# First attention layer of a two-layer kernel: maxima turned into rows by TensorE instead of by DRAM, second batch projected before the first scores

## The chip, the cores and the metric

The kernel runs on one core of one Trainium2 chip. The metric is the device time of one execution in microseconds (us). Of the kernel before, three executions were timed, and one more was recorded by the hardware profiler.

## What is computed

The reference is a network of two layers over x (4 batches of 512 tokens, 256 channels); each layer is a cross-attention and a feed-forward part, each added to x. Only the cross-attention of the first layer is touched by the change:

```
xq = layernorm(x) ;  q = xq @ Wq  (16 heads of 16) ;  k, v = split(ctx @ Wkv)
scores = q . k / sqrt(16) ;  masked keys get -1e9
attn = softmax(scores) ;  out = attn . v ;  out * x_mask @ Wo
```

After it follow a mixture of 8 experts (top 2), a second attention, and a feed-forward part with fake quantisation. Neither the source nor the order of these later stages is changed.

## The kernel before

`attention_l0` (from L177) works on 16 groups: a group i is one batch (i // 4) and four heads. In the trace this stage ends at about 376 us, where the layernorm statistics of the next stage begin.

**Precision by rows.** A score has to be exact to float32, but the matmul takes float32r operands. So q and k are each split into a high and a low part, and the products high*high, high*low and low*high are taken in one matmul by stacking the parts along the contraction: rows 0 to 15 hold one copy, the next 32 both parts. Four more rows are added: two (R_MASK) give the mask, two (R_MAX) give minus the row's maximum, as high and low part. Two heads lie in one tile, at partitions 0 and 64 (HALF).

**Two passes over the scores.** `fill(i, s)` (L464) computes scores with queries on the partitions, 16 of them per group, and DVE's `maximum` (L633) takes the maximum of each row of 512. `s2(i, c, p)` (L477) computes the scores again with keys on the partitions, now with the maxima subtracted by the two extra rows of `qs`, so that ACT's exponential (L575) needs no further operand. `pv(i, c)` (L489) multiplies with v. The maxima come out of DVE as a column per 128 queries and are needed as a row of 512 queries.

**The trip by DRAM before.** POOL splits the 16 columns of maxima of a group into high and low part (`split_max`, L356), DVE transposes them in blocks of 32 (`turn_max`, L640), SP stores them in a scratch tensor in DRAM and, once that store has landed, loads them back as rows of `qs` (`put_max`, L287). The first `s2` of a group waits for these rows (L483).

**Order of the main loop.** It is written out by hand and the same on all engines. In step (i, c), TensorE runs, in this order (L511 to L527): a fill of group i+2; after the first exponential of the step, `s2` of the next step, first pair; a second fill; after the second exponential, the second pair; a third fill; `pv(i, c)`; in the first eight groups at c = 0 and 2 one projection of batch 2 or 3; in some groups at c = 1 and 3 half of a batch's output; a fourth fill. Fills, projections and outputs are numbered items that share three banks of PSUM in turn; `take` waits until DVE has read the item three numbers back. ACT runs two exponentials of 128x1024 per step and nothing else in this loop (L577 to L580). DVE takes the four maxima, and after the first maximum of a group divides and transposes the result of the group before (`normalise`, L646); `pv(i, 0)` waits for the first part of this.

**The ramp before.** Batch 0 is projected, its q and k go through DRAM to be laid out by head (`store_q`, `load`), the maxima of group 0 are taken, batch 1 is projected, the maxima of group 1 are taken, and the loop begins. DVE's layernorm of batches 1 to 3 runs ahead of the maxima of group 0 (L678). ctxT of batches 1 to 3, the rest of the mask and wo are loaded by ACT's queue behind the splits of batch 0 (L560 to L564).

```
L483            pe.wait_ge(max_in[n], (i // NBUF + 1) * MAX_IN)
L577  for i in range(NGRP0):
L578      for c in range(TPB):
L579          exps(i, c, 0)
L580          exps(i, c, 1)
```

## Time and profile before

| | |
|---|---|
| median of 3 executions | 1482.98 us (1479.09 to 1483.75) |
| the profiled execution | 1481.97 us, its span 1480.2 us |
| mean granted TensorE clock of the span | 0.884 |
| bytes moved by DMA over the span | 123.65 MB, 84 GB/s |
| first attention layer | about 0 to 376 us of the span |

PE is TensorE's matmuls, PEld its weight loads, DVE VectorE, ACT ScalarE, POOL GpSimd, SP SyncE (here only a queue of DMAs). The granted clock is 1.00 at 2.4 GHz and 0.50 at 1.2 GHz. An entry such as "[4.34 <-DMA qs<-max_scr]" behind an instruction says that its engine stood idle for 4.34 us before it, and what ended that.

### The profile page before, as it was taken

The page shows a single profiled execution, that of the slowest core. Times are in us where ns is not written, and L with a number is a line of the kernel's source. Part 1 is how long each engine was busy: PE and PEld are TensorE (multiplying, and loading weights), DVE is VectorE, ACT ScalarE, POOL GpSimd, SP SyncE. Part 2 cuts the span into 40 slices and gives each one's busy share as a digit, 9 for nine tenths or more (in the row PEclk, how much of TensorE's full clock was granted, in tenths as well). Part 3 has the DMA queues.
Part 4 walks back from the last instruction along what each step waited for, and adds up shares of the span by engine and source line. Part 5 has one row for each costly group of instructions (what it writes and reads, how often), then busy time and mean ns, then how long its engine had stood idle before and what let it go on. Part 6 is the DMA issues. An engine that isn't in the chain of part 4 may idle for free. (4 is left out here: it accounts for less than half of the span.)

```text
span 1480.2 us, 20177 instructions
## 1 busy us (share of the span) xinstructions
PE 1186.3 (80%) x7234; PEld 865.2 (58%) x7234; DVE 829.8 (56%) x1762; ACT 586.2 (40%) x1270; POOL 152.6 (10%) x210
## 2 busy tenths in 40 slices
PE   3388898898613999999977899998998997399047
PEld 2133343343612999999965567776776765387036
DVE  6568776673472111111106887787787676647961
ACT  1034443444101333333324564565465454048540
POOL 4030201000054000000024100000000000000000
PEclk9589899688655999999988999999999999799569
DMA  5442313221854656565512100000000000200001
GB/s 171 150 98 78 104 52 98 85 73 37 263 210 163 205 209 209 178 231 198 177 50 72 36 1 2 15 1 1 1 1 2 0 2 1 106 0 0 0 0 57
DMA packets 60929, 123.65 MB, mean 84 GB/s; under 512 B 10177, under 2 KB 30785, under 8 KB 60705
## 3 DMA queue, kind: packets, MB, share of 16 engines
q1 hardware_dynamic: 49776, 94.83, 19.5%
q0 software_dynamic: 9136, 23.61, 5.2%
q10 hardware_dynamic: 1920, 3.93, 0.8%
q8 instruction: 60, 0.98, 0.3%
q14 instruction: 37, 0.30, 0.1%
HBM read 92.46 MB, written 29.88 MB: 83 GB/s over the span
## 5 line engine op out<-in xcount | busy, mean ns | idle before, releaser
L638 DVE TENSOR_REDUCE nmax<-psum 128x1 f32<-128x512 f32 x256 | 159.8, 679 | 46.7 <-PE psum L474 46.6
L575 ACT ACTIVATE probs<-psum 128x1024 f32<-128x1024 f32 x128 | 124.6, 1022 | 153.5 <-PE psum L485 153.5
L1073 ACT ACTIVATE hidT<-psum,b1T 128x128 f32<-128x128 f32 x312 | 89.2, 369 | 179.2 <-PE psum L1037 179.1
L1094 DVE TENSOR_TENSOR y<-psum,b 128x256 f32<-128x256 f32 x39 | 16.6, 425 | 243.4 <-PE psum L1048 243.4
L1037 PE MATMUL psum<-xT,w 128*128 128x128 f32 x1248 | 147.8, 277 | 0.0
L1037 PEld LDWEIGHTS psum<-xT,w 128*128 128x128 f32 x1248 | 144.7, 194 | 0.1
L474 PE MATMUL psum<-ks,qs 50*128 50x512 f32 x256 | 110.3, 562 | 39.0 <-DMA ks<-k_scr 28.7
L1048 PE MATMUL psum<-w_all,hidT 128*128 x624 | 141.0, 379 | 0.0
L1379 ACT ACTIVATE pr<-psum,nmax 128x256 f32<-128x256 f32 (+1 forms) x256 | 132.7, 531 | 7.3 <-DVE nmax L1470 3.8
L1048 PEld LDWEIGHTS psum<-w_all,hidT 128*128 128x128 f32 x624 | 115.7, 190 | 14.1
L474 PEld LDWEIGHTS psum<-ks,qs 50*128 50x128 f32 x256 | 45.2, 217 | 128.3 <-DVE nmax L638 73.6
L1308 PE MATMUL psum<-ident,pr 128*128 128x128 f32 x640 | 95.4, 280 | 23.9 <-DVE pr L1484 16.1
L1386 ACT ACTIVATE prT<-psum 128x768 f32<-128x768 f32 x64 | 45.1, 705 | 161.4 <-PE psum L1308 161.4
L1308 PEld LDWEIGHTS psum<-ident,pr 128*128 128x128 f32 x640 | 72.2, 141 | 61.6 <-issue 30.3
L1470 DVE TENSOR_REDUCE nmax<-psum 128x2 f32<-128x512 f32 (+1 forms) x128 | 99.0, 815 | 0.0
L1636 PE MATMUL psum<-wdT,gate 128*128 128x256 f32 x192 | 43.3, 390 | 60.6 <-ACT gate L1690 60.6
L1322 PE MATMUL psum<-prT,v 128*64 128x128 f32 x1280 | 87.9, 281 | 3.4 <-ACT prT L1386 3.4
L1484 DVE TENSOR_SCALAR pr<-pr,inv 128x256 f32<-128x256 f32 (+1 forms) x256 | 87.5, 384 | 4.5
L494 PE MATMUL psum<-probs,vaug 128*32 128x512 f32 x512 | 81.2, 711 | 10.8 <-DVE turned L651 9.9
L1296 PE MATMUL psum<-kT,qT 64*128 64x384 f32 (+1 forms) x512 | 88.2, 464 | 0.7 <-ACT qT L1361 0.7
L485 PE MATMUL psum<-qs,ks 52*128 52x512 f32 x256 | 74.6, 488 | 14.5 <-DMA qs<-max_scr 13.4
L1322 PEld LDWEIGHTS psum<-prT,v 128*64 128x64 f32 x1280 | 69.2, 138 | 26.2 <-issue 19.7
(268 smaller groups left out, 1920.8 us busy)
## 6 DMA issues: line engine op xcount, KB each, us to landing
w<-in_w SPq DMA_DIRECT2D x39, 1024.0 KB, 5.1
w_all<-in_w SPq DMA_DIRECT2D x8, 1024.0 KB, 11.8
xs_scr<-zeros POOLq DMA_DIRECT2D x8, 624.0 KB, 6.9
xs<-xs_scr SPq DMA_DIRECT2D x39, 128.0 KB, 5.0
ys_scr<-y POOLq DMA_DIRECT2D x39, 128.0 KB, 2.0
ks<-k_scr SPq DMA_DIRECT2D x32, 144.0 KB
qs<-q_scr SPq DMA_DIRECT2D x32, 136.0 KB
x_tok<-in_x SPq DMA_DIRECT2D x4, 512.0 KB, 8.9
```

What stands on the lines that cost most here:

```text
L474: nc.tensor.matmul(ps, rows(qs[n], h, 0, R_MAX)[:, p, t * P:(t + 1) * P], rows(ks[n], h, 0, R_MAX)[:, p, :], start=True, stop=True).then_i ...
L575: nc.scalar.activation(probs[:, c % 2, 2 * p:2 * p + 2], psum[:, S2_FIRST + 2 * p:S2_FIRST + 2 * p + 2], ACT.Exp).then_inc(probs_ready, 1)
L638: v.tensor_reduce(nmax[:, i % NBUF, at:at + 1], got("max", i, s), AX.X, ALU.max, negate=True).then_inc(item_read, 1)
L1037: last = nc.tensor.matmul(ps_h[j % 2][:, m], w1_bufs[j % NB][:, k, m * P:(m + 1) * P], xT[:, j % 2, k], start=k == 0, stop=k == KC - 1)
L1048: last = nc.tensor.matmul(ps_y[j % 2], hidT[:, j % 2, m], w, start=m == 0, stop=m == MH - 1)
L1073: nc.scalar.activation(hidT[:, j % 2, m], ps_h[j % 2][:, m], ACT.Gelu_apprx_tanh, bias=bias).then_inc(T_ready, 1)
L1296: last = mm(psum[:, 2 * (u % 2) + a, 0:w], qT[half, g % 2, qt * P:(qt + 1) * P], kT[half, g % 2, k0 * P:k0 * P + w], start=True, stop=True)
L1308: last = nc.tensor.transpose(psum[:, T_BANK + a, c * P:(c + 1) * P], pr[:, u % NPR, a, c * P:(c + 1) * P], ident[:])
L1322: last = mm(psum[DH1 * a:DH1 * (a + 1), OUT_BANK, qt * P:(qt + 1) * P], vv[:, k0 + c, p * P + a * DH1:p * P + (a + 1) * DH1], prT[:, u % 2 ...
L1379: last = nc.scalar.activation(pr[:, u % NPR, a, 0:w], psum[:, 2 * (u % 2) + a, 0:w], ACT.Exp, bias=nmax[:, u % NPR, a:a + 1], accum_out=su ...
L1470: v.tensor_reduce(nmax[:, u % NPR], psum[:, 2 * (u % 2):2 * (u % 2) + 2, 0:w], AX.X, ALU.max, negate=True).then_inc(max_ready, 1)
L1484: last = v.tensor_scalar(pr[:, u % NPR, a, 0:w], pr[:, u % NPR, a, 0:w], inv[:, u % NPR, a:a + 1], None, ALU.mult)
```

## The change

- The rows are laid out anew: R_MAX comes first, at row 32, R_MASK at 34. `qs` gets zeros in its R_MAX rows from DRAM, and the fills now contract over all 52 rows.
- DVE splits the maxima (`split_max`), at the end of the loop over c, into two columns of tiles that are otherwise zero (`mrows`). TensorE transposes these, eight transposes of 128x128 per group in two items "m" of the ring of three banks (`turn_max`). ACT copies two rows for each half out of PSUM into `qs` (`max_rows`), four copies per group. In the loop, the two items of group i+1 are made in the steps c = 1 and c = 2 of group i: on TensorE behind `pv`, projection and output and ahead of the fourth fill, on ACT behind the two exponentials of the step. The store, the loads and the scratch tensor go, as do POOL's two splits.
- Loads of `qs` and `ks` wait for the second scores of the group four back and not for its `pv`.
- The ramp: batch 1 is projected ahead of the fills of group 0; `turn_max(0)` comes in the fills of group 1 behind the fourth, `s2(0, 0)` behind the twelfth. ctxT of batch 1 and the rest of the mask are loaded at the start; wo and ctxT of batches 2 and 3 are issued by ACT behind the first two exponentials. DVE's layernorm of batches 1 to 3 comes between the v and the h phase of batch 1. POOL clears `mrows` and stores one more pair of rows.

The diff, cut to its core (`made(n)` is n + 1; `read(n)` counts the items up to n that are not "m", since ACT and not DVE reads those):

```diff
-R_MASK, R_MAX, R_END = 3 * DH0, 3 * DH0 + 2, 3 * DH0 + 4
+R_MAX, R_MASK, R_LAST, R_END = 2 * DH0, 2 * DH0 + 2, 2 * DH0 + 4, 3 * DH0 + 4
 NGRP0, NFILL = B * NG0, G0 * TPB
 PHASES = ("k", "v", "h", "q")
+RAMP_MAX, RAMP_S2, MAX_STEPS = 4, 12, (1, 2)
...
         projections(b)
-        for s in range(NFILL):
-            put("max", b, s)
+    for s in range(NFILL):
+        put("max", 0, s)
+    for s in range(NFILL):
+        if s == RAMP_MAX:
+            for p in range(G0 // 2):
+                put("m", 0, p)
+        put("max", 1, s)
     for i in range(NGRP0):
         for c in range(TPB):
...
+                    if c in MAX_STEPS and i + 1 < NGRP0:
+                        put("m", i + 1, MAX_STEPS.index(c))
...
-    MAX_IN = 16 * 2
     STORED = 16 * 2 * KC
...
+        mrows = sb("mrows", [P, 2, NP * TPB, P], F32R)
         probs = sb("probs", [P, 2, G0, S])
...
         def bank(n):
             return psum[:, n % 3]
+        def made(n):
+            return n + 1
...
         def store(engine, scr, order, b, m, done):
             for r, part in enumerate(order):
-                engine.dma_start(scr[b, m * HEADS:(m + 1) * HEADS, r * DH0:(r + 1) * DH0], parts[part][:, m].bitcast(F32)).then_inc(done, 16)
+                engine.dma_start(scr[b, m * HEADS:(m + 1) * HEADS, r * (R_LAST - DH0):r * (R_LAST - DH0) + DH0], parts[part][:, m].bitcast(F32)).then_inc(done, 16)
...
-                    sp.wait_ge(pv_done, (i - NBUF + 1) * TPB)
+                    sp.wait_ge(s2_psum, (i - NBUF + 1) * TPB * NP)
                 if i == NBUF:
-                    sp.wait_ge(rows_out, 16 * (B + 2))
+                    sp.wait_ge(rows_out, 16 * (B + 3))
                 if g == 0:
                     sp.wait_ge(k_out, STORED * (b + 1))
                     sp.wait_ge(q_out, STORED * (b + 1))
-                for tile, scr, again, end in ((qs[n], q_scr, AGAIN["q"], R_MAX), (ks[n], k_scr, AGAIN["k"], R_END)):
+                for tile, scr, again in ((qs[n], q_scr, AGAIN["q"]), (ks[n], k_scr, AGAIN["k"])):
                     heads = scr[b].rearrange("(g p h) r n -> g h r p n", p=NP, h=2)
                     for h in HALVES:
-                        sp.dma_start(rows(tile, h, 0, DH0).bitcast(F32), heads[g, h, again * DH0:(again + 1) * DH0]).then_inc(loaded[n], 16)
-                        sp.dma_start(rows(tile, h, DH0, end).bitcast(F32), heads[g, h, 0:end - DH0]).then_inc(loaded[n], 16)
-            def put_max(i):
-                n = i % NBUF
-                sp.wait_ge(maxT_ready, i + 1)
-                if i >= NBUF:
-                    sp.wait_ge(max_in[n], (i // NBUF) * MAX_IN)
-                turned = max_scr[n].rearrange("a j (t c q) -> c (a j t) q", c=4, q=32)
-                sp.dma_start(turned, mpartsT[:, n, :]).then_inc(max_out[n], 16)
-                sp.wait_ge(max_out[n], 16 * (i // NBUF + 1))
-                for h in HALVES:
-                    sp.dma_start(rows(qs[n], h, R_MAX, R_END).bitcast(F32), max_scr[n, 2 * h:2 * h + 2]).then_inc(max_in[n], 16)
+                        sp.dma_start(rows(tile, h, 0, DH0).bitcast(F32), heads[g, h, again:again + DH0]).then_inc(loaded[n], 16)
+                        sp.dma_start(rows(tile, h, DH0, R_END).bitcast(F32), heads[g, h]).then_inc(loaded[n], 16)
             store_q(0)
-            sp.wait_ge(rows_out, 16 * 3)
-            for i in range(NBUF):
+            sp.wait_ge(rows_out, 16 * 4)
+            for i in range(NBUF - 1):
                 load(i)
-            put_max(0)
             store_q(1)
-            put_max(1)
+            load(NBUF - 1)
             for i in range(NGRP0):
                 if i < 2 * NG0 and i % NG0 == 3:
                     store_q(2 + i // NG0)
                 if i + NBUF < NGRP0:
                     load(i + NBUF)
-                if i + 2 < NGRP0:
-                    put_max(i + 2)
         @block.gpsimd
         def _(pool):
...
             pool.affine_select(out=ident[:], in_=ident[:], compare_op=ALU.not_equal, fill=1.0, base=0,
...
         @block.gpsimd
         def _(pool):
...
             pool.memset(ones[:], 1.0).then_inc(set_ready, 1)
-            pool.wait_ge(set_ready, 1)
-            pool.dma_start(q_scr[:, :, R_MASK - DH0:R_MAX - DH0].rearrange("b h r n -> (b h) r n"), ones[:]).then_inc(rows_out, 16)
-            pool.dma_start(k_scr[:, :, R_MAX - DH0:R_END - DH0].rearrange("b h r n -> (b h) r n"), ones[:]).then_inc(rows_out, 16)
+            pool.memset(mrows[:].bitcast(F32), 0.0).then_inc(set_ready, 1)
+            pool.wait_ge(set_ready, 2)
+            none = mrows[0:B * H0].bitcast(F32).rearrange("p a m n -> p (a m n)")[:, 0:2 * S].rearrange("p (r n) -> p r n", r=2)
+            for scr, first, values in ((q_scr, R_MAX, none), (q_scr, R_MASK, ones[:]), (k_scr, R_MAX, ones[:])):
+                pool.dma_start(scr[:, :, first - DH0:first - DH0 + 2].rearrange("b h r n -> (b h) r n"), values).then_inc(rows_out, 16)
             for n in range(NV):
                 pool.memset(vaug[n][:], 1.0).then_inc(set_ready, 1)
             pool.memset(zeros[:], 0.0).then_inc(set_ready, 1)
-            pool.wait_ge(set_ready, NV + 2)
+            pool.wait_ge(set_ready, NV + 3)
...
-                pool.dma_start(k_scr[b, :, R_MASK - DH0:R_MAX - DH0].rearrange("h r n -> r h n"),
+                pool.dma_start(k_scr[b, :, R_MASK - DH0:R_LAST - DH0].rearrange("h r n -> r h n"),
...
-            def split_max(i):
-                pool.wait_ge(item_read, read(number["max", i, NFILL - 1]))
-                if i >= 2:
...
...
             mask_rows(0)
             projections(0, "k")
             projections(0, "q")
-            split_max(0)
             for b in range(1, B):
                 mask_rows(b)
             projections(1, "k")
             projections(1, "q")
-            split_max(1)
             for i in range(NGRP0):
                 if i < 2 * NG0:
                     projections(2 + i // NG0, PHASES[i % NG0])
                 elif i - 2 * NG0 < E0:
                     pool.dma_start(xs_parts[:, i - 2 * NG0].rearrange("p (a z) -> p a z", a=4), zeros[:].unsqueeze(1).to_broadcast([P, 4, ZEROS // 4])).then_inc(zeroed, 16)
-                if i + 2 < NGRP0:
-                    split_max(i + 2)
...
             def take(n):
-                if n >= 3:
-                    pe.wait_ge(item_read, n - 2)
+                if n >= 3 and names_in_order[n - 3][0] == "m":
+                    _, i, p = names_in_order[n - 3]
+                    pe.wait_ge(max_in, i * NP + p + 1)
+                elif n >= 3:
+                    pe.wait_ge(item_read, read(n - 3))
                 return bank(n)
...
+                pe.wait_ge(wo_in, 16)
...
-                nc.tensor.matmul(ps, rows(qs[n], h, 0, R_MAX)[:, p, t * P:(t + 1) * P], rows(ks[n], h, 0, R_MAX)[:, p, :],
+                nc.tensor.matmul(ps, rows(qs[n], h, 0, R_END)[:, p, t * P:(t + 1) * P], rows(ks[n], h, 0, R_END)[:, p, :],
                                  start=True, stop=True).then_inc(item_psum, 1)
+            def turn_max(i, p):
+                ps = take(number["m", i, p])
+                pe.wait_ge(parts_ready, i + 1)
+                for t in range(TPB):
+                    last = nc.tensor.transpose(ps[:, t * P:(t + 1) * P], mrows[:, i % 2, p * TPB + t].bitcast(F32), ident[:])
+                last.then_inc(item_psum, 1)
...
-                    pe.wait_ge(max_in[n], (i // NBUF + 1) * MAX_IN)
+                    pe.wait_ge(max_in, (i + 1) * NP)
...
-                for s in range(NFILL):
-                    fill(b, s)
-            for p in range(NP):
-                s2(0, 0, p)
-            pe.wait_ge(wo_in, 16)
+            for s in range(NFILL):
+                fill(0, s)
+            for s in range(NFILL):
+                if s == RAMP_MAX:
+                    for p in range(NP):
+                        turn_max(0, p)
+                if s == RAMP_S2:
+                    for p in range(NP):
+                        s2(0, 0, p)
+                fill(1, s)
             for i in range(NGRP0):
...
+                    if c in MAX_STEPS and i + 1 < NGRP0:
+                        turn_max(i + 1, MAX_STEPS.index(c))
                     fill(i + 2, 4 * c + 3)
...
+            act.dma_start(ctxT[:, 1], ctxT_dram[1].rearrange("(k p) n -> p k n", p=P)).then_inc(ctx_in[1], 16)
+            act.dma_start(kv_i[:, S:], kvmask_dram[S:].partition_broadcast(P)).then_inc(kv_rest, 16)
...
-            act.dma_start(ctxT[:, 1], ctxT_dram[1].rearrange("(k p) n -> p k n", p=P)).then_inc(ctx_in[1], 16)
-            act.dma_start(kv_i[:, S:], kvmask_dram[S:].partition_broadcast(P)).then_inc(kv_rest, 16)
-            act.dma_start(wo[:], wo_dram).then_inc(wo_in, 16)
-            for b in range(2, B):
-                act.dma_start(ctxT[:, b], ctxT_dram[b].rearrange("(k p) n -> p k n", p=P)).then_inc(ctx_in[b], 16)
...
+            def max_rows(i, p):
+                n = number["m", i, p]
+                act.wait_ge(item_psum, made(n))
+                for h in HALVES:
+                    last = nc.scalar.activation(rows(qs[i % NBUF], h, R_MAX, R_MASK)[:, p], rows(bank(n), h, R_MAX, R_MASK), ACT.Copy)
+                last.then_inc(max_in, 1)
+            for p in range(NP):
+                max_rows(0, p)
             for i in range(NGRP0):
                 for c in range(TPB):
                     exps(i, c, 0)
                     exps(i, c, 1)
+                    if i == c == 0:
+                        act.dma_start(wo[:], wo_dram).then_inc(wo_in, 16)
+                        for b in range(2, B):
+                            act.dma_start(ctxT[:, b], ctxT_dram[b].rearrange("(k p) n -> p k n", p=P)).then_inc(ctx_in[b], 16)
+                    if c in MAX_STEPS and i + 1 < NGRP0:
+                        max_rows(i + 1, MAX_STEPS.index(c))
...
-            def turn_max(i):
+            def split_max(i):
                 if i >= NGRP0:
                     return
-                dve.wait_ge(parts_ready, i + 1)
-                v.transpose(mpartsT[:, i % NBUF], mparts[:, i % 2].bitcast(F32)).then_inc(maxT_ready, 1)
+                m = nmax[:, i % NBUF].rearrange("p (h m) -> p m h", h=2)
+                columns = mrows[:, i % 2].rearrange("p m (h n) -> p m h n", h=2)
+                high, low = columns[:, :, :, R_MAX], columns[:, :, :, R_MAX + 1]
+                dve.wait_ge(item_read, read(number["max", i, NFILL - 1]))
+                v.tensor_copy(high, m).then_inc(hi_ready, 1)
+                dve.wait_ge(hi_ready, i + 1)
+                v.tensor_tensor(low, m, high.bitcast(F32), ALU.subtract).then_inc(parts_ready, 1)
...
-            for b in range(2):
-                for phase in PHASES:
-                    for k in range(KC):
-                        keep(b, phase, k)
-                if b == 0:
+            for phase in PHASES:
+                for k in range(KC):
+                    keep(0, phase, k)
+            dve.wait_ge(kv_rest, 16)
+            v.tensor_scalar(kv[:, S:], kv_i[:, S:], 0.0, None, ALU.is_gt).then_inc(mask_ready, 1)
+            dve.wait_ge(mask_ready, 2)
+            for phase in PHASES:
+                if phase == "h":
                     dve.wait_ge(x_in, 16 * B)
                     layernorm_steps(nc, chain, x_tok, TPB, hn[:, TPB:], st2, True, hn_ready, NT - TPB)
-                for s in range(NFILL):
-                    maximum(b, s)
-                    if b and s == 2:
-                        turn_max(0)
-                if b == 0:
-                    dve.wait_ge(kv_rest, 16)
-                    v.tensor_scalar(kv[:, S:], kv_i[:, S:], 0.0, None, ALU.is_gt).then_inc(mask_ready, 1)
-                    dve.wait_ge(mask_ready, 2)
+                for k in range(KC):
+                    keep(1, phase, k)
+            for s in range(NFILL):
+                maximum(0, s)
+            split_max(0)
+            for s in range(NFILL):
+                maximum(1, s)
+            split_max(1)
             for i in range(NGRP0):
                 for c in range(TPB):
                     maximum(i + 2, 4 * c)
                     if c == 0 and i:
                         normalise(i - 1)
                     maximum(i + 2, 4 * c + 1)
-                    if c == 0:
-                        turn_max(i + 1)
                     maximum(i + 2, 4 * c + 2)
                     if c % 2 == 0 and i < 2 * NG0:
                         keep(2 + i // NG0, PHASES[i % NG0], c // 2)
                     if c % 2 and i % NG0 == 3 and i > NG0:
                         add_output(i // NG0 - 1, c // 2)
                     maximum(i + 2, 4 * c + 3)
+                split_max(i + 2)
             normalise(NGRP0 - 1)
             for t in range(TPB):
                 n = number["last", t]
-                dve.wait_ge(item_psum, read(n))
+                dve.wait_ge(item_psum, made(n))
                 ps = bank(n) if t < TPB - 1 else psum[:, S2_FIRST]
                 at = (B - 1) * TPB + t
                 v.scalar_tensor_tensor(out=x_tok[:, at], in0=ps[:, 0:D], scalar=xmask[:, at:at + 1], in1=x_tok[:, at],
                                        op0=ALU.mult, op1=ALU.add).then_inc(item_read, 1)
-            dve.wait_ge(item_read, len(number))
+            dve.wait_ge(item_read, read(len(number) - 1))
             dve.wait_ge(x_done, 2 * B - 1)
```

## Rows read from the trace of the kernel before

**Rows 1.** Page, part 1, and the beginning of the chain that ended last
```profile
PE 1186.3 (80%) x7234; PEld 865.2 (58%) x7234; DVE 829.8 (56%) x1762; ACT 586.2 (40%) x1270; POOL 152.6 (10%) x210
...
1270.62 5.26 DVE ln_stats L100 x16
```

**Rows 2.** Windows over the loop: us, busy of PE, PEld, DVE, ACT, POOL, then clock
```profile
97.00:240.00 143.00, 127.76 (x625) 53.52 (x624) 105.31 (x185) 62.63 (x66) 23.30 (x41) 0.93 0.28 77
240.00:341.00 101.00, 87.92 (x413) 36.00 (x413) 72.77 (x130) 46.08 (x48) 6.13 (x16) 0.78 0.25 79
```

**Rows 3.** Timeline of PE, 323 to 331 us (start, us, what)
```profile
323.54 0.40 PE L485 MATMUL psum<-qs,ks 52*128 52x512 f32 x2
...
324.92 1.06 PE L494 MATMUL psum<-probs,vaug 128*32 128x512 f32 x8
325.91 0.50 PE L474 MATMUL psum<-ks,qs 50*128 50x512 f32 x2
326.25 0.40 PE L485 MATMUL psum<-qs,ks 52*128 52x512 f32 x2
...
328.42 1.06 PE L494 MATMUL psum<-probs,vaug 128*32 128x512 f32 x8 [0.73 <-DVE turned L651]
...
330.49 0.73 PE L485 MATMUL psum<-qs,ks 52*128 52x512 f32 x2
```

**Rows 4.** Timeline of ACT, the same stretch
```profile
323.99 1.94 ACT L575 ACTIVATE probs<-psum 128x1024 f32<-128x1024 f32 x2 [0.81 <-PE psum L485]
```

**Rows 5.** Waits of PE, 100 to 380 us: us in total, times, longest
```profile
PE psum L485 <- DMA qs<-max_scr: 13.4, 7, 4.3
```

**Rows 6.** Timeline of PE from the longest of these waits
```profile
176.46 1.19 PE L485 MATMUL psum<-qs,ks 52*128 52x512 f32 x3 [4.34 <-DMA qs<-max_scr]
...
188.27 0.79 PE L474 MATMUL psum<-ks,qs 50*128 50x512 f32 x2
```

**Rows 7.** Timeline of PE, 210 to 212 us (four transposes) and 281 to 286 us
```profile
210.61 0.66 PE L418 MATMUL psum<-ident,hn 128*128 128x128 f32 x4
211.20 0.51 PE L474 MATMUL psum<-ks,qs 50*128 50x512 f32 x2
...
281.73 0.63 PE L485 MATMUL psum<-qs,ks 52*128 52x512 f32 x2
...
285.29 0.79 PE L474 MATMUL psum<-ks,qs 50*128 50x512 f32 x2
```

**Rows 8.** Groups, 0 to 420 us: nearest copies and small operations
```profile
L866 ACT ACTIVATE hT<-psum 128x512 f32<-128x512 f32 x8 | 4.8, 597 | 36.1 <-PE psum L823 36.1
L653 DVE RECIPROCAL inv<-turned 128x16 f32<-128x16 f32 x16 | 4.1, 254 | 0.6
L644 DVE STREAM_TRANSPOSE mpartsT<-mparts 128x32 f32<-128x32 f32 x16 | 3.1, 191 | 0.0
L540 ACT ACTIVATE kneg<-kv_i,sc_add,sc_mul 2x512 fp32r<-2x512 f32 (+1 forms) x2 | 2.5, 1238 | 44.5 <-DVE kv_i L685 38.7 <-DVE kv_i L667 5.8
```

**Rows 9.** Timeline of the ramp: PE, then DVE
```profile
59.94 1.22 PE L474 MATMUL psum<-ks,qs 50*128 50x512 f32 x3 [28.74 <-DMA ks<-k_scr]
...
69.40 5.43 PE L403 MATMUL psum<-ctxT,wk 128*128 128x512 f32 x8
...
78.12 1.04 PE L418 MATMUL psum<-ident,hn 128*128 128x128 f32 x8
...
84.08 0.50 PE L474 MATMUL psum<-ks,qs 50*128 50x512 f32 x2
...
97.26 1.94 PE L494 MATMUL psum<-probs,vaug 128*32 128x512 f32 x8
...
31.84 4.00 DVE L100 BATCH_NORM_STATS2 ln0b_stats<-x_tok 128x6 f32<-128x256 f32 x12
...
60.76 9.66 DVE L638 TENSOR_REDUCE nmax<-psum 128x1 f32<-128x512 f32 x16 [14.63 <-PE psum L474]
```

**Rows 10.** DMA issues, 0 to 380 us: KB each, median us to landing
```profile
ctxT<-in_ctxT ACTq DMA_DIRECT2D x4, 512.0 KB, 9.2
```

29 lines of the change are left out of this document (10 added, 19 removed).

## The prediction

> **What bounds the kernel now.** The page's first part comes first: TensorE is busy 80% of the span [rows 1]. That is a mean over stages, and the chain that ended last begins only at 1270.62 us [rows 1], long after the stage touched here. So the stage is read by itself, in windows, timelines and waits. A microsecond that it loses or gains reaches the end, since the next stage begins with a layernorm of its result.
>
> The windows show TensorE busy 127.76 of 143 us in the first part of the loop and 87.92 of 101 us in the second, where DVE has 72.77 and ACT 46.08 [rows 2]. By share, TensorE is the bound and ACT is idle half of the time. The timeline of one step shows how tight that idle time lies. Take as zero the start of the first `s2`, at 323.54; its data is made by +0.4 us. ACT starts its pair at +0.45 (323.99) and has it done at +2.39, its first half at +1.45 [rows 3, 4]. TensorE meanwhile makes the second pair and a fill, runs `pv` from +1.38 (324.92) to +2.37 (325.91), two fills, and starts the next `s2` at +2.71 (326.25) [rows 3]. That `s2` needs the first exponential, done at +1.45: a slack of 1.26 us. ACT is fast enough only because its pair starts before `pv` and runs beside it.
>
> At a group's border the step is 326.25 to 330.49 = 4.24 us, with 0.73 us in which `pv` waits for DVE's transpose [rows 3]. A whole group without projection is 4.24 + 3 x 2.71 = 12.4 us at full clock. The trip by DRAM (`put_max`) shows as 7 waits of 13.4 us together [rows 5], the longest 4.34 us [rows 6].
>
> **The change, part by part.** *The trip by DRAM goes:* -13.4 us of waits [rows 5]. POOL's two splits and SP's DMAs lie beside other work, so they give nothing; SP's queue keeps loads and stores alone, and none of the loads was late in the loop. That loads now wait for `s2` instead of `pv` also gives nothing for that reason; it moves DMA traffic earlier by about a microsecond.
>
> *TensorE's transposes:* the nearest row is an item of four transposes of 128x128, 0.59 us from start to the next instruction (210.61 to 211.20) [rows 7]. Two such items per group are 1.2 us on the busiest engine. The fills' longer contraction costs nothing: both move 512 columns, and with two more rows of contraction the `s2` pair takes 0.40 us [rows 3]; the fills run at the same pace.
>
> *ACT's copies:* no row has two partitions out of PSUM. From below stands a copy of 128x512 out of PSUM at 0.597 us, from above the activation of 2x512 and 2x1536, 1.238 us as mean of both [rows 8]. I take 0.6, since the columns and the source are the same; an item of two copies is 1.2 us. By the sum of ACT's busy time (46.08 of 101 us) four copies per group are hidden. By their place they are not, and this is the step on which I rest. `max_rows` stands in ACT's queue behind the exponentials of step c and ahead of those of step c+1, but its item comes from TensorE only behind `pv(i, c)`. So the pair that started at +0.45 now waits: `pv` ends at +2.37, the transposes at +2.96, their data is there about 0.1 later (the item's 0.66 us against 0.59), the copies end at +4.28, the first exponential at +5.28, and the next `s2` starts at +5.33. TensorE has two fills between, until about +3.3, and then stands for 2 us. The step is 5.33 us in place of 2.71, +2.62. In the second such step the second `s2` also waits for its exponential (+0.97 in place of +0.65), so it ends at 5.65, +2.94; the step behind it gets +0.35. A projection ahead of the item moves both sides and leaves the difference. Together 5.9 us per group.
>
> What orders ACT cannot be read from a loop that held nothing but exponentials; the rows show them one behind the other, each for its own matmul [rows 4]. The Trainium skill, "Perfetto Trace Analysis", section "Tensor Engine Instruction (MATMUL, LD_WEIGHTS)", says that ACT, DVE and GpSimd issue strictly in order. By that rule the sum for the item is the 2.62 us above; if ACT could take the exponential first, the item would cost TensorE its 0.59 us alone.
>
> *DVE's split* moves in front of the first maximum of the next group, and so in front of the transpose for which `pv` already waits. Two small operations with a wait between: the nearest is 0.254 us for 128x16 [rows 8], so 0.5 us, less what the transpose that goes (0.191 us) [rows 8] took later in the same step: +0.3 to +0.4. With the above that is 6.2 us per group, and 15 groups have such items: +93 us. Bounds: with copies of 0.4 us and half of the split hidden 5.3 us per group (80 us), with copies of 0.8 us 7.0 us (105 us).
>
> *The ramp:* before, fills of group 0 start at 59.94, batch 1 is projected from 69.40, and the loop's first `pv` is at 97.26 [rows 9]. After, TensorE projects batch 1 in its gap, which begins at 59.94 - 28.74 = 31.2, but the h and q phases wait for DVE, where the layernorm of 12 tiles (31.84 to 60.76 - 14.63 = 46.13, 14.3 us) [rows 9] comes behind the v phase. k and v took 8.7 us (69.40 to 78.12) [rows 9], so they are done at about 40 us, the layernorm at 54; from the h transposes to the first fill it was 6 us (78.12 to 84.08) [rows 9], most of it behind DVE's hT, so the fills start at 60 us, 62 at half clock, as before. The loads issue earlier, but they are not late then. The fills of group 0 are paced by DVE, 9.66 us [rows 9], to about 71. From there, group 1's fills take another 9.7 us, the two items with their copies about 2 us (the ring has three banks and two of them wait for ACT), and the first exponentials lie beside the last four fills. First `pv` at about 83 us: -14 us. If the fills can start at 54, it is -21; if the items stall more, -10.
>
> *The late loads:* wo and ctxT of batch 2 are issued only behind the first pair of exponentials, and TensorE wants ctxT 1.7 us later, for the projection behind `pv(0, 0)`. ctxT took 9.2 us to land with much beside it [rows 10]. Some 7 us from the issue leaves a stall of about 5.5 us; the bounds are 2 and 9.
>
> *The clock:* the granted clock is 0.93 in the part with projections and 0.78 in the part without, whose steps have nothing to fill them [rows 2]; at 0.50 a step from `s2` to the end of `pv` takes 3.56 us (281.73 to 285.29) [rows 7] in place of 2.37, and a group without waits 4 x 1.45 = 5.8 us longer, if the fill and the two halves of `s2` scale alike. After the change TensorE stands still twice in every group, in both parts. If the first part falls to 0.75, half clock for another 0.36 of the time, that is 9 groups x 0.36 x 5.8 us = 19 us; if the clock holds, 0. I take 10.
>
> **The sum:** -13.4 + 93 - 14 + 5.5 + 10 = +81 us. Against the profiled execution's 1481.97 us that gives 1563; the median shown is 1.0 us higher than that execution, which is within what the runs scatter. Forecast 1563 us.
>
> **The rivals.**
> *A. The clock stays low for most of the loop.* For it: the part without projections already has 0.78 [rows 2], and after the 4.34 us wait the matmuls run at half speed for 12 us (176.46 to 188.27, 0.79 us for the two fills that take 0.50 elsewhere) [rows 3, 6]. Then most groups run at 0.50: another 30 to 50 us, 1595 to 1615. Against it: at half clock the same work fills the gaps.
> *B. Only part of ACT's delay reaches TensorE,* because DVE's lag at a group's border, 0.73 us of wait [rows 3], is worked off in the stall, and copies of two rows are cheap. Then 3 to 4 us per group, 45 to 60 us, and 1515 to 1535.
> *C. ACT's order costs nothing, and the change gains.* -13.4 (waits), -14 (ramp) with the late loads in time, transposes and split inside waits that exist anyway, and -6 us from matmuls that no longer run at half clock behind the longest wait (12 us at half clock, so 6 lost) [rows 6]: about 1449 us. It decides at ACT's slack: the item would have to be copied by +1.7 us, so that the exponential is done at +2.71. `pv` alone ends at +2.37, which speaks strongly against it.
> *D. Gains and costs cancel.* With ACT's order free but transposes and split on the path, 15 x (1.2 + 0.35) = 23 us stand against 13.4 + 8.5 (the ramp less the late loads): no change, 1483 us.
>
> **How the numbers follow.** Forecast 0.70, A 0.12, B 0.10, C 0.05, D 0.03. The range takes the forecast with its bounds (80 to 105 us for the loop, the ramp -10 to -21, the clock 0 to 19: +45 to +110 once not all of them fall to one side), and part of A and of B: 1515 to 1605. A measurement can tell about 0.3%, 4.4 us, from no change. Faster has C, 0.05; same has D, 0.03; slower the rest, 0.92.
>
> **What would show it.** Right: waits of ACT's `max_rows` for TensorE's transposes some 30 times, about 2 to 3 us each; the steps c = 1 and c = 2 at 5.3 to 5.7 us at full clock; waits of `s2` for `probs` of about 50 us in total, where there are hardly any now; first `pv` at about 83 us; ctxT late once, behind the first `pv`; a granted clock below 0.9 over the loop. Wrong: steps c = 1 and 2 as long as c = 3, which would leave the gains of the ramp alone.

## The result and the profile after

| | before | after |
|---|---|---|
| median of 4 executions | 1481.03 us (1476.91 to 1483.75) | 1590.79 us (1589.24 to 1594.22) |
| the profiled execution, its span | 1481.97 us, 1480.2 us | 1594.22 us, 1592.5 us |
| mean granted clock of the span | 0.884 | 0.849 |

The kernel became slower: ratio 1.0747, 95% interval 1.0712 to 1.0781. The forecast was 1563 us, the range 1515 to 1605. Sign and range held; the size fell 28 us short.

The first part of the page, of the kernel after:

```profile
PE 1269.8 (80%) x7362; PEld 901.1 (57%) x7362; DVE 842.7 (53%) x1778; ACT 622.7 (39%) x1334; POOL 149.3 (9%) x180
```

TensorE's share is 80%, as before [rows 1], though 112 us were added. A stall and a slow clock cancel in a share: the one lowers it, the other stretches busy time. So this row says nothing, and the stage is read by itself. It ends where the statistics of the next stage begin. The timeline of DVE, first of before, then of after:

```profile
376.58 5.32 DVE L100 BATCH_NORM_STATS2 ln_stats<-x_tok 128x6 f32<-128x256 f32 x16 [0.55 <-DVE x_tok L707]
```

```profile
490.89 5.32 DVE L101 BATCH_NORM_STATS2 ln_stats<-x_tok 128x6 f32<-128x256 f32 x16 [0.55 <-DVE x_tok L732]
```

That is +114.3 us, and the span grew by 112.3, so all of it is in this stage and the rest of the kernel gave 2.0 back. The windows of after, in the columns of [rows 2], with a third for the part of the loop that now comes later:

```profile
97.00:240.00 143.00, 116.18 (x456) 47.87 (x449) 75.70 (x129) 55.76 (x68) 14.94 (x19) 0.75 0.22 59
240.00:341.00 101.00, 82.66 (x342) 34.90 (x342) 55.75 (x97) 42.20 (x51) 9.66 (x12) 0.74 0.30 95
341.00:480.00 139.00, 112.37 (x450) 46.29 (x450) 58.94 (x106) 56.96 (x67) 0.00 (x0) 0.65 0.05 13
```

In the same 143 us TensorE ran 456 matmuls in place of 625, and the granted clock is 0.75 in place of 0.93 [rows 2]. Between two levels of 1.00 and 0.50 a mean of 0.75 is half of the time at 1.2 GHz, and 0.65 is 70% of it. The waits of the first 480 us (us in total, times, longest):

```profile
ACT qs L583 <- PE psum L472: 203.9, 31, 14.9
...
PE psum L483 <- ACT probs L577: 54.2, 47, 2.3
```

Of the 31 waits of ACT one, of 14.9 us, lies in the ramp; the 30 of the loop are 188.9 us together. The wait by [rows 5] is gone, and the wait that the prediction named stands in its place, on the same instruction (`s2`, now L483). The timeline of TensorE, two steps with items at full clock:

```profile
95.20 0.40 PE L483 MATMUL psum<-qs,ks 52*128 52x512 f32 x2
...
96.80 1.06 PE L492 MATMUL psum<-probs,vaug 128*32 128x512 f32 x8
97.80 0.66 PE L472 MATMUL psum<-ident,mrows 128*128 128x128 f32 x4
98.39 0.49 PE L464 MATMUL psum<-ks,qs 52*128 52x512 f32 x2
100.78 0.50 PE L483 MATMUL psum<-qs,ks 52*128 52x512 f32 x2 [1.90 <-ACT probs L577]
...
103.35 1.98 PE L392 MATMUL psum<-ctxT,wk 128*128 128x512 f32 x4
105.17 0.60 PE L472 MATMUL psum<-ident,mrows 128*128 128x128 f32 x4
...
108.10 0.50 PE L483 MATMUL psum<-qs,ks 52*128 52x512 f32 x2 [1.41 <-ACT probs L577]
```

And ACT beside it:

```profile
98.49 1.19 ACT L583 ACTIVATE qs<-psum 2x512 fp32r<-2x512 f32 x2 [6.28 <-PE psum L472]
99.71 1.94 ACT L577 ACTIVATE probs<-psum 128x1024 f32<-128x1024 f32 x2
```

Read the two together. The scores of the next step are begun at 95.20, so the exponential could start some 0.45 us later; ACT stands still instead, because the copy of the maxima is ahead in its queue and its data is transposed only behind `pv`. The copies run from 98.49, the exponentials from 99.71, and `s2` at 100.78 has waited 1.90 us. The step is 100.78 - 95.20 = 5.58 us in place of 2.71 [rows 3].

### The profile page after: what moved, and what is told of

The parts are those of the page before. It is cut to its first block and busy times, and to the rows that moved or that the text cites. A ratio compares the mean times of both kernels' runs of the same rounds, so it can differ in the third digit from the quotient of the medians.

```text
span 1592.5 us, 20441 instructions
## 1 busy us (share of the span) xinstructions
PE 1269.8 (80%) x7362; PEld 901.1 (57%) x7362; DVE 842.7 (53%) x1778; ACT 622.7 (39%) x1334; POOL 149.3 (9%) x180
## 5 line engine op out<-in xcount | busy, mean ns | idle before, releaser
L655 DVE TENSOR_REDUCE nmax<-psum 128x1 f32<-128x512 f32 x256 | 165.6, 684 | 111.7 <-PE psum L464 110.9
L464 PE MATMUL psum<-ks,qs 52*128 52x512 f32 x256 | 123.4, 618 | 8.1 <-DMA ks<-k_scr 3.3
L483 PE MATMUL psum<-qs,ks 52*128 52x512 f32 x256 | 84.0, 593 | 54.2 <-ACT probs L577 54.2
L583 ACT ACTIVATE qs<-psum 2x512 fp32r<-2x512 f32 x64 | 37.7, 590 | 204.3 <-PE psum L472 203.9
L492 PE MATMUL psum<-probs,vaug 128*32 128x512 f32 x512 | 105.2, 908 | 14.6 <-DVE turned L674 13.7
L464 PEld LDWEIGHTS psum<-ks,qs 52*128 52x128 f32 x256 | 53.4, 247 | 73.0 <-issue 34.6
L483 PEld LDWEIGHTS psum<-qs,ks 52*128 52x128 f32 x256 | 40.0, 254 | 84.8 <-ACT probs L577 81.6
```

Of the source, the lines that this page charges most:

```text
L464: nc.tensor.matmul(ps, rows(qs[n], h, 0, R_END)[:, p, t * P:(t + 1) * P], rows(ks[n], h, 0, R_END)[:, p, :], start=True, stop=True).then_i ...
L483: last = nc.tensor.matmul(psum[:, S2_FIRST + 2 * p + h], rows(ks[n], h, 0, R_END)[:, p, c * P:(c + 1) * P], rows(qs[n], h, 0, R_END)[:, p, ...
L492: last = nc.tensor.matmul(psum[SLOT * j:SLOT * (j + 1), O_BANK], vaug[b % NV][:, c, (g * G0 + j) * SLOT:(g * G0 + j + 1) * SLOT], probs[:, ...
L655: v.tensor_reduce(nmax[:, i % NBUF, at:at + 1], got("max", i, s), AX.X, ALU.max, negate=True).then_inc(item_read, 1)
```

## The experiments

All kernels were timed beside the kernel before on the same chip, three groups of them; ratios are to that kernel. A time is the median of 4 to 12 executions. The medians of the kernel before in the three groups were 1480.81, 1478.87 and 1480.06 us, so a difference between runs of two groups can be off by some 2 us. The edits are cut to their core.

### TensorE's items one step ahead of ACT's copies (E1)

TensorE makes each item one step earlier, still behind `pv`. ACT's program stays as it is in the kernel after: its copies stand behind the exponentials of the steps c = 1 and c = 2 in both, which is now one step behind the item that they copy:

```diff
-RAMP_MAX, RAMP_S2, MAX_STEPS = 4, 12, (1, 2)
+RAMP_MAX, RAMP_S2, MAX_STEPS = 4, 12, (0, 1)
...
-                    if c in MAX_STEPS and i + 1 < NGRP0:
-                        max_rows(i + 1, MAX_STEPS.index(c))
+                    if c - 1 in MAX_STEPS and i + 1 < NGRP0:
+                        max_rows(i + 1, MAX_STEPS.index(c - 1))
```

> The same work as in the changed kernel, but TensorE makes the two items of rows in steps 0 and 1 and ACT copies each of them one step later, behind the exponentials of steps 1 and 2. Place theory (the loss is the exponentials that stand behind a copy that waits for TensorE): steps with an item 3.3 to 3.9 us at full clock in place of 5.6, waits of the second scores for the exponentials below 20 us in total, 1490 to 1515 us. Work theory (the loss is the time of transposes and copies themselves, wherever they stand): at least 1560 us. Clock theory (transposes by themselves keep TensorE's clock low): granted clock over the loop stays at 0.71, at least 1550 us.

Measured: 1474.03 us (1467.85 to 1478.92), ratio 0.9954 (0.9935 to 0.9974). Same transposes, same copies, same waits on semaphores, the same order on ACT, another place in TensorE's queue: 117 us less than after, and below the kernel before. So the cost of the change is that an item stands on TensorE behind the scores whose exponentials stand on ACT behind that item's copy. If transposes and copies had cost their own time wherever they stand, at least 1560 us were expected, and if the transposes held the clock down, at least 1550; neither came. The waits, from 80 to 480 us:

```profile
PE psum L483 <- ACT probs L577: 1.6, 3, 0.8
...
ACT qs L583 <- PE psum L472: 59.7, 27, 5.4
```

ACT still stands idle for the transposes 27 times, but TensorE waits for the exponentials 1.6 us in all, in place of 54.2. The time is 16 us better than the lower end expected. Its windows show a higher clock, which was not in the expectation; how much of the 16 us it gives was not split off:

```profile
97.00:240.00 143.00, 124.88 (x668) 54.59 (x666) 108.52 (x191) 78.31 (x93) 23.31 (x29) 0.98 0.32 85
240.00:341.00 101.00, 87.57 (x489) 38.38 (x488) 74.36 (x134) 64.58 (x78) 0.00 (x0) 0.91 0.24 75
```

ACT is busier than in the kernel before (78.31 of 143 us against 62.63 [rows 2]), and the clock is 0.98 and 0.91, above the kernel before. In its timeline the first copies of a group wait for their item and are done at 256.59, still ahead of the next scores, for which ACT then waits 0.55 us; the second lie between two pairs of exponentials, without a wait:

```profile
255.40 1.19 ACT L583 ACTIVATE qs<-psum 2x512 fp32r<-2x512 f32 x2 [1.91 <-PE psum L472]
257.14 1.94 ACT L577 ACTIVATE probs<-psum 128x1024 f32<-128x1024 f32 x2 [0.55 <-PE psum L483]
259.19 1.19 ACT L583 ACTIVATE qs<-psum 2x512 fp32r<-2x512 f32 x2
260.40 1.94 ACT L577 ACTIVATE probs<-psum 128x1024 f32<-128x1024 f32 x2
```

On TensorE the step with the second item goes from an `s2` at 256.38 to one at 259.41, and the step in which ACT copies that item from there to 262.42:

```profile
256.38 0.72 PE L483 MATMUL psum<-qs,ks 52*128 52x512 f32 x2
...
258.49 0.66 PE L472 MATMUL psum<-ident,mrows 128*128 128x128 f32 x4
...
259.41 0.40 PE L483 MATMUL psum<-qs,ks 52*128 52x512 f32 x2
...
262.42 0.39 PE L483 MATMUL psum<-qs,ks 52*128 52x512 f32 x2
```

The steps take 3.03 and 3.01 us in place of 5.58, less than the 3.3 to 3.9 expected. (The second holds no item, only the wait named next.) What the new place still costs is a wait of the fills for a bank that ACT has not read yet, 14 times, 7.6 us in all from 80 to 480 us.

### The copies' time, their wait, the transposes (E2, E3, E4)

E2 takes ACT's copies of groups 1 to 15 away, and what waited for them waits for group 0's alone; the transposes stay. So it leaves out the subtraction of the maxima in these groups.

```diff
-                    if c in MAX_STEPS and i + 1 < NGRP0:
-                        max_rows(i + 1, MAX_STEPS.index(c))
```

> The transposes stay where they are, ACT's copies of groups 1 to 15 are left out, so these groups' exponentials are taken without the maximum subtracted. Place theory: ACT is free, the transposes cost TensorE their 1.2 us per group and DVE's split 0.35: 1475 to 1500 us, steps with an item 3.3 us. Work theory: the copies' 2.4 us per group go, the rest stays: about 1555 us. Clock theory: the granted clock over the loop stays at about 0.71 and the time at 1550 us or more.

E3 keeps the copies in their place, but for groups 1 to 15 they read a constant tile and wait only for the fills of their group, long done; the subtraction is left out as in E2.

```diff
-                n = number["m", i, p]
-                act.wait_ge(item_psum, made(n))
+                if i == 0:
+                    n = number["m", i, p]
+                    act.wait_ge(item_psum, made(n))
+                else:
+                    act.wait_ge(item_psum, made(number["max", i, NFILL - 1]))
...
+                    source = rows(bank(n), h, R_MAX, R_MASK) if i == 0 else rows(ones, h, R_MAX, R_MASK)[:, 0]
```

> Transposes and ACT's four copies per group stay in their places, but the copies take ones from a constant tile and do not wait for the transposes (the same value is added to all scores of a row, the maxima are left out for groups 1 to 15). Place theory: the copies of 1.2 us fit into the 1.26 us that the first exponential has to spare: 1480 to 1505 us. Work theory: as the changed kernel, 1580 to 1590 us.

E4 takes TensorE's items out of the loop and lets the same constant copies wait for `pv` of the step, behind which the item was; the maxima of groups 1 to 15 are left out.

```diff
-                    if c in MAX_STEPS and i + 1 < NGRP0:
-                        turn_max(i + 1, MAX_STEPS.index(c))
...
+                    act.wait_ge(pv_done, (i - 1) * TPB + MAX_STEPS[p] + 1)
```

> The opposite: no transposes for groups 1 to 15, but ACT's copies (of ones) wait for pv of the step, which comes just ahead of where the transposes were. Place theory: the stall stays, less the 0.6 us of each item: 1555 to 1580 us, clock over the loop below 0.8. Work theory: at most 1530 us (only the copies are left). Clock theory: the clock comes back to 0.87 and the time to 1530 us or less.

| | us | ratio | 95% interval |
|---|---|---|---|
| E2, no copies | 1471.91 (1468.29 to 1472.53) | 0.9932 | 0.9907 to 0.9957 |
| E3, copies that don't wait | 1476.41 (1470.21 to 1479.55) | 0.9960 | 0.9938 to 0.9981 |
| E4, wait for `pv`, no items | 1547.39 (1545.75 to 1549.51) | 1.0450 | 1.0418 to 1.0483 |

Both E2 and E3 came below the ranges expected, by 3 and 4 us. Sixty copies of about 0.6 us, in the very place that costs 117 us, cost 4.5 us if they need not wait (E3 against E2), and as the two intervals overlap, it may be nothing. A wait of ACT for `pv` alone, with no transpose at all, costs 71 us (E4 against E3), which is 8 us under the lower end expected. Three things make the 43 us between E4 and after. One item took 0.59 us at full clock and 1.05 at half (below), so 18 to 31 us are the 30 items' own. In the first eight groups the item of c = 2 stands behind a projection as well, for which E4's copies do not wait: `s2` then waits 0.67 us at most in E4's timeline, and 1.36 to 1.48 us in that of after, some 10 us in all. The rest, with what the clock adds, was not split further. The windows of E4:

```profile
97.00:240.00 143.00, 117.95 (x490) 44.70 (x490) 88.25 (x156) 68.94 (x81) 13.03 (x16) 0.80 0.25 64
240.00:341.00 101.00, 82.89 (x330) 33.02 (x329) 59.31 (x105) 44.47 (x54) 9.68 (x12) 0.69 0.31 95
```

The clock is low here too, without transposes, and high in E1 with all of them. The Trainium skill, "TensorE: Matmul & The Clock Gate", Part 4 (PE-mode transpose), says that the full clock does not come on for transposes. The trace disagrees for transposes mixed among other matmuls, eight per group: E1's clock is 0.98 in its first window.

### The stall filled with work (E7)

Does the low clock cost time, or does it only sit in the stalls? E7 is the kernel after, but the two fills between an item and the `s2` that waits are computed five times each, into the same bank. That is work on TensorE and nothing else, in the places where it stood still.

```diff
+                for _ in range(times):
+                    last = nc.tensor.matmul(ps, rows(qs[n], h, 0, R_END)[:, p, t * P:(t + 1) * P], rows(ks[n], h, 0, R_END)[:, p, :],
+                                            start=True, stop=True)
...
-                    fill(i + 2, 4 * c)
+                    fill(i + 2, 4 * c, 5 if c - 1 in MAX_STEPS else 1)
...
-                    fill(i + 2, 4 * c + 3)
+                    fill(i + 2, 4 * c + 3, 5 if c in MAX_STEPS else 1)
```

> The changed kernel, but TensorE computes the two fills that lie in each stall five times over instead of once (0.85 us more each at full clock, in 2 us of idle time). It does more work, so it can be faster only by its clock. If the low clock is a consequence of the stalls and makes up the 30 us by which the loop lost more than 6.2 us per group: granted clock over the loop 0.9 or more, 1540 to 1565 us. If the clock makes no difference, or the transposes hold it down: 1590 us or more.

Measured: 1564.28 us (1554.75 to 1571.09), ratio 1.0586 (1.0566 to 1.0605): 27 us less than after by the medians and 24 us by the ratios (1.0747 less 1.0586), with 224 matmuls more (14 groups, four fills each, four times more). Its windows:

```profile
97.00:240.00 143.00, 125.54 (x620) 59.00 (x619) 86.57 (x148) 62.88 (x76) 13.46 (x17) 0.90 0.23 61
240.00:341.00 101.00, 88.89 (x422) 43.66 (x420) 56.72 (x99) 44.89 (x54) 9.68 (x12) 0.84 0.33 101
```

0.90 and 0.84 in place of 0.75 and 0.74, where 0.9 or more had been expected over the loop. The profiled execution is the fastest of the five (1554.75 us), so its windows show the clock a little high (0.886 over the span; the others have 0.873 to 0.882). Added work can save time only by the clock, so the clock costs at least some 24 us of after's time; the added work lies partly on the path, so the full price is higher.

### The item ahead of `pv` (E9)

```diff
+                    if c in MAX_STEPS and i + 1 < NGRP0:
+                        turn_max(i + 1, MAX_STEPS.index(c))
                     pv(i, c)
...
-                    if c in MAX_STEPS and i + 1 < NGRP0:
-                        turn_max(i + 1, MAX_STEPS.index(c))
```

The order of the item numbers is changed with it; ACT's order is that of after.

> The changed kernel with one thing moved: TensorE makes the item of rows just ahead of pv instead of behind pv and projection; ACT's order stays. By the place theory's own arithmetic the item is there 1.0 us earlier at full clock, so a step with one takes 4.3 and 4.6 us in place of 5.3 and 5.65, and where a projection follows it covers the rest: 15 x 2.0 + 8 x 1.0 = 38 us less, and 10 to 25 us less from a higher clock: 1528 to 1545 us. If what counts is only that ACT waits there at all, however long, 1580 us or more; if ACT is free again as soon as pv no longer stands ahead, 1480 us.

Measured: 1506.83 us (1504.07 to 1516.4), ratio 1.0202 (1.0163 to 1.0241), 21 us under the lower end expected. The direction is as expected, the size is not. TensorE's timeline at full clock, then at half:

```profile
130.93 0.66 PE L472 MATMUL psum<-ident,mrows 128*128 128x128 f32 x4
131.52 1.07 PE L492 MATMUL psum<-probs,vaug 128*32 128x512 f32 x8
...
133.92 0.50 PE L483 MATMUL psum<-qs,ks 52*128 52x512 f32 x2 [0.90 <-ACT probs L577]
...
332.70 1.21 PE L483 MATMUL psum<-qs,ks 52*128 52x512 f32 x2
...
334.70 1.11 PE L472 MATMUL psum<-ident,mrows 128*128 128x128 f32 x4
335.75 1.94 PE L492 MATMUL psum<-probs,vaug 128*32 128x512 f32 x8
...
338.21 0.57 PE L483 MATMUL psum<-qs,ks 52*128 52x512 f32 x2
```

At full clock the stall is 0.90 us in place of 1.90: ACT's copies now have `pv` (about 1 us) beside them. At half clock `pv` takes 1.9 us, covers copies and exponential, and no wait is left. With half of the stall gone the clock in the first window is 0.94, and from 80 to 480 us the waits of `s2` for the exponentials are 19.3 us in place of 54.2. The stage ends at 403.10 in place of 490.89, so these 35 us are less than half of what is saved. The rest was not taken apart; that shorter stalls leave the clock up is argued from these windows.

### The ramp alone (E5)

E5 is the kernel before with only the new order of the ramp and of the loads; the maxima still go by DRAM.

```diff
+            for s in range(NFILL):
+                fill(0, s)
+            for s in range(NFILL):
+                fill(1, s)
+                if s == 12:
+                    for p in range(NP):
+                        s2(0, 0, p)
```

> The kernel before with the new ramp alone: both batches projected ahead of all maxima, layernorm between v and h, loads of ctxT and mask at the start, of wo and the later ctxT behind the first exponentials; the rows of maxima still travel by DRAM and the order of rows stays. If the ramp is worth what the changed kernel's trace shows (first pv at 91.0 us in place of 97.3), 1472 to 1478 us; if it is worth what was forecast (14 us), 1465 to 1470 us; if the gain is used up by something that only the new rows allow, 1480 us or more.

Measured: 1478.48 us (1473.73 to 1486.51), ratio 0.9997 (0.9978 to 1.0016): no difference. TensorE's first `s2` in its timeline, and the waits from 80 to 480 us:

```profile
96.26 1.22 PE L488 MATMUL psum<-qs,ks 52*128 52x512 f32 x4 [12.76 <-DMA qs<-max_scr]
...
PE psum L488 <- DMA qs<-max_scr: 30.6, 8, 12.8
```

The profiled execution, 1486.48 us, is the second longest of the twelve, so its rows show the path and not the time. The fills of group 1 come early, but the store of the maxima stands in SP's queue behind the loads of the groups: it is issued at 85.38, 6.9 us behind DVE's transpose, and SP waits 8.4 us for it to land. The first `s2` waits 12.76 us for the rows, and the first `pv` is at 100.75 in place of 97.26. With the maxima by DRAM the new ramp gives nothing.

### Toward a better version (E6, E8, E10)

E6 is E1 with DVE's split of the maxima behind the transpose for which `pv` waits:

```diff
+                if i < NGRP0 - 2:
+                    split_max(i + 2)
...
-                split_max(i + 2)
```

> The first experiment's order (copies one step later) with DVE's split moved behind the transpose for which pv waits. If the split in front of it costs 0.4 us per group as forecast, the waits of pv for DVE fall from 16.5 to about 10 us and the time by 4 to 7 us, to 1467 to 1470 us. If that wait is covered by something else, no change: 1474 us.

E8 is E6 with POOL's stores of batch 1's k held back until batch 0's stores of q have landed:

```diff
+                if b == 1:
+                    pool.wait_ge(q_out, STORED)
```

> As the experiment with the split moved, and POOL stores batch 1's k only when batch 0's q has landed. If batch 0's q stores were late (16.9 us of waiting of the SP queue) because batch 1's k stores ran beside them, the first fills start some 3 to 6 us earlier, limited by the q phase of batch 1 at about 64 us, and the time falls by 2 to 5 us: 1463 to 1467 us. If not, as that experiment or slower.

E10 is E8 with DVE's transpose of the previous group's result ahead of the first maximum of the group:

```diff
+                    if c == 0 and i:
+                        turned_first(i - 1)
```

> The fastest version so far (copies one step later, split moved, stores in turn), and DVE transposes the result of the group before ahead of the first maximum of the group instead of behind it. The wait of pv for this transpose, 0.7 us per group, goes, if the first maximum, which is late by 0.7 us now, is not what the next fills wait for: 6 to 9 us less, 1455 to 1459 us. If the next fill waits for that maximum in its place: no change, 1464 us.

| | us | ratio | 95% interval |
|---|---|---|---|
| E6 | 1466.34 (1461.30 to 1468.61) | 0.9919 | 0.9900 to 0.9937 |
| E8 | 1464.01 (1461.42 to 1469.06) | 0.9911 | 0.9893 to 0.9930 |
| E10 | 1462.80 (1461.80 to 1469.68) | 0.9896 | 0.9870 to 0.9923 |

The wait of `pv` for the transposed result, in E1, E6 and E10, and a wait that E10 has more of:

```profile
PE psum L492 <- DVE turned L674: 16.5, 14, 1.4
```

```profile
PE psum L492 <- DVE turned L674: 10.0, 14, 0.9
```

```profile
PE psum L466 <- DVE nmax L657: 6.2, 6, 1.2
...
PE psum L494 <- DVE turned L675: 0.9, 1, 0.9
```

E6 wins back the split's 6.5 us of waits, and about as much time as it was expected to. E8 shortens SP's wait for the stores of q in the ramp from 18.5 to 10.9 us, but its wait for the low part of q grows from 28.5 to 32.8 us, and the first fill starts at 66.06 against 64.88 in E6, where 3 to 6 us earlier had been expected; the first `pv` comes at 89.81 against 88.39. So the time lies in the range expected without the reason given for it, and it is not distinguishable from E6's. E10 removes the wait for the transpose nearly altogether, and the fills wait for the maxima instead (6.2 us against 3.2 in E8); against E8 it makes no difference that can be told. All three beat both kernels, by about 1% of the kernel before.

## Why the prediction was right in sign and short in size

**ACT's place in the queue: right, as mechanism and as price.** The step on which the forecast rested was that in-order ACT delays the exponential by the whole chain `pv`, transposes, copies. Step c = 1 was forecast at 5.33 us and is 5.58. Step c = 2 was forecast at 5.65, plus a projection that lies in it here and takes 105.17 - 103.35 = 1.82, 7.47 us; it is 108.10 - 100.78 = 7.32. Waits of `s2` for the exponentials were forecast at about 50 us, they are 54.2. The Trainium skill, "Perfetto Trace Analysis", section "Tensor Engine Instruction (MATMUL, LD_WEIGHTS)", has ACT issue strictly in order; by that rule the exponential waits behind the copy, and the trace agrees, with ACT standing still until 98.49, 3.3 us after the scores of the next step were begun. Rivals C and D, which needed ACT's order to be free, fall with it, and so does B: DVE's lag was not worked off in the stall, `pv` waits for it 13.7 us in the kernel after.

**The copies:** taken at 0.6 us each. The groups of the first 500 us have them, with their source, the transposes:

```profile
L583 ACT ACTIVATE qs<-psum 2x512 fp32r<-2x512 f32 x64 | 37.7, 590 | 204.3 <-PE psum L472 203.9
...
L472 PE MATMUL psum<-ident,mrows 128*128 128x128 f32 x128 | 26.6, 347 | 0.0
```

590 ns for two partitions, against 597 for 128 [rows 8]: right.

**ACT's waits were named with a wrong size.** Forecast were 30 of 2 to 3 us; the loop has 30, of 6.3 us on average. I had counted from the moment when the next exponential could start. ACT waits from the end of its last exponentials, before `pv` has even begun. It changes nothing in the sum, since TensorE feels only the end of the wait.

**The clock was mis-sized, and by more than the whole miss.** The term was +10 us, its upper bound 19. From the first `pv` to the stage's end before took 376.58 - 97.26 = 279.3 us and after 490.89 - 91.02 = 399.9, +120.6. Measured waits and work account for part of it: waits for exponentials +53 (54.2 against 1.1), the transposes about +25 (26.6 us less the ramp's two items), `pv`'s waits for the transposed result +4 (13.7 against 9.9), the fills' for the maxima -3, the trip by DRAM -13.4. That is 66, and 55 are left, which I put down to TensorE's work running slower. E7 shows some 24 of these to be the clock's as a lower bound; the rest is the remainder of this sum and no more. The error had three parts. A fall of the first part to 0.75 stood in the prediction as the bound, at 19 us, and I took about half of it; it came whole. The later part, at 0.78 already [rows 2], was taken as if it stayed; it fell to 0.74 and 0.65. And a step at half clock was priced at 1.45 us more. TensorE's timeline at half clock:

```profile
404.34 1.21 PE L483 MATMUL psum<-qs,ks 52*128 52x512 f32 x2
...
408.20 1.12 PE L472 MATMUL psum<-ident,mrows 128*128 128x128 f32 x4
...
411.65 0.80 PE L483 MATMUL psum<-qs,ks 52*128 52x512 f32 x2 [1.60 <-ACT probs L577]
...
419.02 0.50 PE L483 MATMUL psum<-qs,ks 52*128 52x512 f32 x2 [1.61 <-ACT probs L577]
```

Two steps of 7.31 and 7.37 us, 1.8 longer than at full clock, and the wait is still there: TensorE's chain ahead of the copies (`s2`, fills, `pv`, transposes) is what got longer, and the gap, which begins behind it, hides none of that. As an estimate: by the granted clock of the windows, after has 221 us of the loop at half clock and before 71 (20 and 44 from [rows 2], 7 from its last 35 us at 0.90). Of such time 1.8 of 7.37 us are lost in these steps, and 1.19 of 3.56 in that of [rows 7], so 150 us more of it are 36 to 50 us, near the remainder of 55. "At half clock the same work fills the gaps", held against rival A, was wrong for this chain. A itself wanted most groups at 0.50 and 1595 to 1615 us; by the windows the clock was low for 50 to 70% of the time, and 1590.79 lies nearer to A than to the forecast.

**The loop's own term** was +93 (80 to 105). What is measured for it is 53 + 25 + 4 - 3 = 79 us, at the low bound. The wait at half clock is 1.6 and not 1.9 us, and the fills that had waited for DVE no longer do.

**The ramp was mis-sized:** forecast -14 us (first `pv` at 83), measured -6.2 (91.02). The prediction said that the loads "are not late then". Timeline of TensorE, then the waits of SP's queue from 0 to 110 us:

```profile
58.87 5.39 PE L414 MATMUL psum<-hT,wq 128*128 128x512 f32 x8 [1.97 <-DVE hT L625]
67.51 0.73 PE L464 MATMUL psum<-ks,qs 52*128 52x512 f32 x3 [3.25 <-DMA ks<-k_scr]
...
91.02 1.93 PE L492 MATMUL psum<-probs,vaug 128*32 128x512 f32 x8
92.88 2.05 PE L392 MATMUL psum<-ctxT,wk 128*128 128x512 f32 x4
```

```profile
SPq L292 <- DMA k_scr<-k_hi: 16.9, 1, 16.9
SPq L292 <- DMA q_scr<-q_hi: 5.3, 1, 5.3
```

The loads of group 0 wait in SP's queue for the stores of k and q, 16.9 and 5.3 us, and the first fill starts at 67.51, behind 3.25 us of waiting, not at 60 to 62. So the loads are 3.25 of the 5.5 to 7.5 us; the rest is ahead of them, as the projection of q ran at half clock (5.39 us, to 64.26) and began at 58.87 only. `pv` at 91.02 is at half clock too.

**The late loads:** forecast +5.5 us, measured 0. The projection that needs ctxT starts at 92.88, right at the end of `pv`, without a wait. Both numbers of the term were off: ACT issues that load at 87.96, 4.9 us ahead of its use and not 1.7, and these loads landed in 5.0 us (median) and not in 7.

In sum, forecast against measured: trip by DRAM -13.4 and -13.4; loop +93 and +79; ramp -14 and -6; late loads +5.5 and 0; clock +10 and about +55; behind the stage 0 and -2. That is +81 and +112. The loop and the late loads erred by 20 us in one direction, the ramp and the clock by 53 in the other. That these went against each other is luck: without the first, the time would have come out at about 1611 us, outside the range.

## What to carry to other kernels

When a copy out of PSUM is added to an in-order engine, ask what its data waits for and what stands behind it in the queue: here the engine was idle half of the time and 60 copies of 0.6 us cost 117 us, and in the same place of ACT's queue, with their data made one step earlier by TensorE, they cost next to nothing. Where TensorE sets the pace, price a repeated stall twice, by its length and by what half clock adds to the work between the stalls; here the first was 53 us of waits, and the second the remainder of 55 us, of which E7 shows some 24. And a shortened ramp is worth only what the slowest queue behind it lets through.

## What was not expected of the hardware

- With stalls of 1.4 to 2 us twice per group of some 25 us, the granted clock was 0.75 in a stretch where it had been 0.93; filling them with useless matmuls made the kernel 24 to 27 us faster.
- Without the stalls the clock is higher than in the kernel before (0.98 and 0.91 in E1, against 0.93 and 0.78), and E1 is 0.5% faster than it in spite of eight transposes more per group. That the clock pays for them is argued, as the waits for DRAM are gone too.
- The copy of 2x512 out of PSUM took as long (590 ns) as one of 128x512 (597 ns).
